# Key tiles normalised eight at a time, with the inverse roots taken by Ln and Exp instead of Sqrt and a reciprocal

### Which function is being tuned?

```python
z   = layernorm(x)                       # per token, D = 1024, eps 1e-5
out = gelu(z)
k   = out / max(norm(out), 1e-12)        # unit vectors
ema_sim = k @ (ema / norm(ema))
seq_sim = max over earlier tokens s < t of k[t] @ k[s]     # first token: ema_sim
fam = w * seq_sim + (1 - w) * ema_sim
x1  = x + out * (1 - alpha + alpha * exp(-tau * fam))
z2  = layernorm(x1)
y   = x1 + z2 @ W.T + lora(z2) / 16      # lora: 8 experts of rank 16 under a softmax gate
```

### What was edited?

The groups of four become pairs of groups: the statistics of eight tiles, one pass of roots for all eight, eight gelus and sums of squares, one more pass of roots, then the eight scalings with their four slots. Each root and reciprocal becomes Ln on ScalarE followed by Exp with scale -0.5 on ScalarE, in the scheduler's set "lnexp" where it was "gelu". Tiles, buffers and all other operations stay.

```diff
--- before.py
+++ after.py
@@ -537,39 +537,53 @@
             sraw16[:, m:m + 1], colbuf[:, cbuf, 0:n], axis=AX),
             reads=[("colbuf", cbuf)], writes=[("sraw", m)])
 
-    def keygroup(gi, t0, n):
-        g2 = gi % 2
-        tiles = order[t0: t0 + n]
-        for i, tid in enumerate(tiles):
-            emit_key_tile(gi, i, tid, (GS * gi + i) % 10)
-        p.op("scalar", lambda e, g2=g2: e.activation(
-            rtmp8[:, g2, :].unsqueeze(2), mvg[:, g2, :, 1:2], AF.Sqrt, bias=constf[:, 0:1]),
-            reads=[("mv", g2, i) for i in range(GS)] + [("constf",)],
-            writes=[("rtmp8", g2)], cost=310.0, act_set="gelu")
-        p.op("vector", lambda e, g2=g2: e.reciprocal(
-            rstd8[:, g2, :], rtmp8[:, g2, :]),
-            reads=[("rtmp8", g2)], writes=[("rstd8", g2)], cost=200.0)
-        p.op("vector", lambda e, g2=g2: e.scalar_tensor_tensor(
-            mb8[:, g2, :].unsqueeze(2), mvg[:, g2, :, 0:1], -1.0,
-            rstd8[:, g2, :].unsqueeze(2), ALU.mult, ALU.mult),
-            reads=[("rstd8", g2)] + [("mv", g2, i) for i in range(GS)],
-            writes=[("mb8", g2)], cost=160.0)
-        for i, tid in enumerate(tiles):
-            emit_key_tile_b(gi, i, tid, (GS * gi + i) % 10)
-        p.op("vector", lambda e, g2=g2: e.tensor_scalar(
-            ss8[:, g2, :], ss8[:, g2, :], 1e-24, None, ALU.max),
-            reads=[("ss", g2, i) for i in range(GS)],
-            writes=[("ss", g2, i) for i in range(GS)])
-        p.op("scalar", lambda e, g2=g2: e.activation(
-            rtmp8[:, g2, :], ss8[:, g2, :], AF.Sqrt),
-            reads=[("ss", g2, i) for i in range(GS)], writes=[("rtmp8", g2)],
-            cost=310.0, act_set="gelu")
-        p.op("vector", lambda e, g2=g2: e.reciprocal(
-            inv8[:, g2, :], rtmp8[:, g2, :]),
-            reads=[("rtmp8", g2)], writes=[("inv8", g2)], cost=200.0)
-        for j in range(n // 2):
-            emit_key_tile_c(gi, 2 * j, tiles[2 * j], (t0 + 2 * j) % 10)
-            emit_key_tile_c(gi, 2 * j + 1, tiles[2 * j + 1], (t0 + 2 * j + 1) % 10)
+    def keypair(pi):
+        t0 = 8 * pi
+        tiles = order[t0: t0 + 8]
+        allmv = [("mv", g2, i) for g2 in (0, 1) for i in range(GS)]
+        allss = [("ss", g2, i) for g2 in (0, 1) for i in range(GS)]
+        for idx, tid in enumerate(tiles):
+            emit_key_tile(2 * pi + idx // 4, idx % 4, tid, (t0 + idx) % 10)
+        p.op("scalar", [
+            lambda e, g2=g2: e.activation(
+                rtmp8[:, g2, :].unsqueeze(2), mvg[:, g2, :, 1:2], AF.Ln,
+                bias=constf[:, 0:1])
+            for g2 in (0, 1)],
+            reads=allmv + [("constf",)],
+            writes=[("rtmp8", 0), ("rtmp8", 1)], cost=620.0, act_set="lnexp")
+        p.op("scalar", [
+            lambda e, g2=g2: e.activation(
+                rstd8[:, g2, :], rtmp8[:, g2, :], AF.Exp, scale=-0.5)
+            for g2 in (0, 1)],
+            reads=[("rtmp8", 0), ("rtmp8", 1)],
+            writes=[("rstd8", 0), ("rstd8", 1)], cost=620.0, act_set="lnexp")
+        p.op("vector", [
+            lambda e, g2=g2: e.scalar_tensor_tensor(
+                mb8[:, g2, :].unsqueeze(2), mvg[:, g2, :, 0:1], -1.0,
+                rstd8[:, g2, :].unsqueeze(2), ALU.mult, ALU.mult)
+            for g2 in (0, 1)],
+            reads=[("rstd8", 0), ("rstd8", 1)] + allmv,
+            writes=[("mb8", 0), ("mb8", 1)], cost=320.0)
+        for idx, tid in enumerate(tiles):
+            emit_key_tile_b(2 * pi + idx // 4, idx % 4, tid, (t0 + idx) % 10)
+        p.op("vector", lambda e: e.tensor_scalar(
+            ss8[:, :, :], ss8[:, :, :], 1e-24, None, ALU.max),
+            reads=allss, writes=allss)
+        p.op("scalar", [
+            lambda e, g2=g2: e.activation(rtmp8[:, g2, :], ss8[:, g2, :], AF.Ln)
+            for g2 in (0, 1)],
+            reads=allss, writes=[("rtmp8", 0), ("rtmp8", 1)],
+            cost=620.0, act_set="lnexp")
+        p.op("scalar", [
+            lambda e, g2=g2: e.activation(
+                inv8[:, g2, :], rtmp8[:, g2, :], AF.Exp, scale=-0.5)
+            for g2 in (0, 1)],
+            reads=[("rtmp8", 0), ("rtmp8", 1)],
+            writes=[("inv8", 0), ("inv8", 1)], cost=620.0, act_set="lnexp")
+        for j in range(4):
+            gi = 2 * pi + (2 * j) // 4
+            emit_key_tile_c(gi, (2 * j) % 4, tiles[2 * j], (t0 + 2 * j) % 10)
+            emit_key_tile_c(gi, (2 * j + 1) % 4, tiles[2 * j + 1], (t0 + 2 * j + 1) % 10)
             qk_slot((t0 + 2 * j) // 2)
 
 
@@ -628,10 +642,8 @@
             rstd16[:, m:m + 1], rtmp16[:, m:m + 1], AF.Exp, scale=-0.5),
             reads=[("rtmp16", m)], writes=[("rstd16", m)], cost=300.0, act_set="lnexp")
 
-    t0 = 0
-    for gi, n in enumerate([GS] * (NTILE // GS)):
-        keygroup(gi, t0, n)
-        t0 += n
+    for pi in range(NTILE // (2 * GS)):
+        keypair(pi)
 
     for g4 in range(4):
         gates_batch(g4)
```

### What does the profiler show before the change?

The page is one execution under the profiler, slowest core; times in us unless marked ns, Lnnn a source line. Parts: engine busy times, 40 slices in busy tenths (PEclk is TensorE's granted clock), DMA queues, the critical chain, the costliest instruction groups (busy, mean ns, idle before and its releaser), DMA issues.

```text
span 396.4 us, 5516 instructions; the slowest of 8 cores (390.7 to 396.5 us)
## 1 busy us (share of the span) xinstructions
PE 242.9 (61%) x1732; PEld 135.0 (34%) x1762; DVE 231.4 (58%) x553; ACT 148.4 (37%) x238; POOL 60.7 (15%) x38
## 2 busy tenths in 40 slices
PE   0100000257474677688778858888878588897791
PEld 0000000155143344355334534444435344444440
DVE  0222164645765858545765754439889796877523
ACT  1100028655675371731460182122453344233410
POOL 0000000733243404115022103300000000000000
PEclk9999999999698899999899998999989999998995
DMA  7957400326060603203203121232330222022222
GB/s 180 334 184 203 154 18 0 112 100 211 3 206 7 207 7 107 86 21 107 106 2 106 22 85 15 93 108 106 107 97 11 107 107 107 13 95 107 107 107 107
DMA packets 11665, 39.30 MB, mean 99 GB/s; under 512 B 1259, under 2 KB 2283, under 8 KB 11636
## 3 DMA queue, kind: packets, MB, share of 16 engines
q1 hardware_dynamic: 6528, 25.17, 18.4%
q10 hardware_dynamic: 5108, 13.78, 10.6%
HBM read 30.55 MB, written 8.39 MB: 98 GB/s over the span
## 4 chain that ended last, share of the span: by engine, by line
PE 36%; DVE 19%; ACT 16%; issue 16%; DMA 10%; DVEq 1%; ACTq 0%; SPq 0%
PE ps L507 19%; DMA xbuf<-wt 5%; PE ps L684 4%; PE ps L687 4%; ACT xbuf L422 4%; ACT h L422 3%; PE ps L455 3%; ACT L422 3%; DVE colbuf L528 2%; DVE st L411 2%; DVE kT L461 2%; PE ps L678 2%; PE ps L657 2%; DMA ztile<-ema 2%; DMA xbuf<-x 2%
## 5 line engine op out<-in xcount | busy, mean ns | idle before, releaser
L507 PE MATMUL ps<-kT 128*128 128x512 bf16 (+3 forms) x622 | 135.1, 368 | 37.5 <-ACT kT L465 14.1
L507 PEld LDWEIGHTS ps<-kT 128*128 128x128 bf16 x640 | 53.8, 102 | 83.7 <-issue 45.8
L455 PE MATMUL ps<-identb,ktok 128*128 128x128 bf16 x256 | 21.7, 234 | 69.8 <-POOL ktok L446 52.0
L528 DVE TENSOR_REDUCE colbuf<-ps 128x1 f32<-128x512 f32 (+3 forms) x80 | 47.4, 604 | 17.5 <-PE ps L514 9.0
L446 POOL TENSOR_TENSOR ktok<-h,inv 128x1024 bf16<-128x1024 f32 x16 | 30.3, 1893 | 157.8 <-DVE inv L567 130.5
L465 ACT CAST kT<-ps 128x512 bf16<-128x512 f32 x32 | 18.6, 582 | 81.7 <-PE ps L455 75.3
L684 PE MATMUL ps<-wTb,kT 128*128 128x512 bf16 x123 | 48.0, 390 | 1.8 <-DVE rinv L704 1.0
L687 PE MATMUL ps<-wTb,kT 128*128 128x512 bf16 x125 | 48.5, 388 | 0.4 <-issue 0.2
L455 PEld LDWEIGHTS ps<-identb,ktok 128*128 128x128 bf16 x256 | 17.2, 105 | 72.7 <-issue 71.5
L446 POOL TENSOR_TENSOR ktok<-xbuf,inv 128x1024 bf16<-128x1024 f32 x16 | 30.3, 1893 | 38.6 <-PE ps L455 38.6
L461 DVE CAST kT<-ps 128x512 bf16<-128x512 f32 x32 | 22.0, 686 | 23.2 <-PE ps L455 23.2
(11 more groups left out here) (100 smaller groups left out, 292.8 us busy)
## 6 DMA issues: line engine op xcount, KB each, us to landing
xbuf<-x SPq DMA_DIRECT2D x16, 1024.0 KB, 5.5
xbuf<-x ACTq DMA_DIRECT2D x8, 1024.0 KB, 4.9
y<-h SPq DMA_DIRECT2D x8, 1024.0 KB, 4.0
xbuf<-wt ACTq DMA_DIRECT2D x8, 512.0 KB, 4.5
xbuf<-ut ACTq DMA_DIRECT2D x1, 512.0 KB
xbuf<-vp ACTq DMA_DIRECT2D x1, 512.0 KB
xbuf<-gw ACTq DMA_DIRECT2D x1, 32.0 KB
identb<-ident ACTq DMA_DIRECT2D x1, 32.0 KB, 7.3
```

What stands on the lines that cost most here:

```text
L455: fns.append(lambda e, c=c, ps=ps: e.matmul(ps[:, (c % 4) * 128:(c % 4) * 128 + 128], ktok[:, buf, c * 128:(c + 1) * 128], ident[:, :], st ...
L507: fns.append(lambda e, c=c, pt=pts[bi], off=off, W=W, iswin=iswin: e.matmul(pt[:, 0:W], kT[:, c, 128 * m:128 * m + 128], kT[:, c, off:off ...
L528: p.op("vector", lambda e, pt=pts[bi], W=W, ci=cb_idx: e.reduce_max(colbuf[:, cbuf, ci:ci + 1], pt[:, 0:W], axis=AX), reads=[ptoks[bi]], w ...
```

### How long did it take before?

| | |
|---|---|
| median of 3 runs | 398.9 us (397.91 to 398.96) |
| the profiled execution | 398.03 us |
| its span, slowest core | 396.4 us (cores 390.7 to 396.5) |
| TensorE / VectorE / ScalarE / GpSimd busy | 242.9 / 231.4 / 148.4 / 60.7 us |
| table loads on ScalarE in the key tiles | 8 at L422, 8 at L563, 1 at L545 |
| load of two x tiles, issue to landing | 5.5 us median (16 of them) |
| the chain that ended last | TensorE 36%, VectorE 19%, ScalarE 16%, issue 16%, DMA 10% |
| TensorE busy, 80 to 260 us | 136.0 us |

### What was predicted before the run?

From 50 to about 205 us the key tiles were taken as latency-bound, GpSimd waiting for inverse norms and TensorE for GpSimd. Fourth eight 8 us late, 4 us given back: 398.9 + 8 - 4 = about 403 us, range 391 to 413.

### What happened to the run time?

Change in run time: +3.8%.

The changed kernel is slower: a ratio of 1.0379 to the kernel before (95% interval 1.0348 to 1.0411), that is 413.3 us where the kernel before takes 398.2 us. Executions in which the cores of a die ran at a lower clock than usual (430 us) are left out of the ratio. The profiled execution took 412.37 us, with a span of 410.7 us on its slowest core, 14.3 us more than before.

The account below looks back on a forecast made before the run.

Parts of the forecast that it names:

- lost prefetch: Key tiles: the ring of ten holds only two of the next eight tiles; the other six wait for the sixth scaling.
- Some 11.5 us of table loads is saved and spent on lost prefetch: Key tiles: about half of 16 table loads and the one at the start go, 9 x 1.28 = 11.5 us of ScalarE.
- The first scaling near 80 us, the second eight near 120 us: GpSimd's first scaling starts near 80 us instead of 68.6, after statistics and gelus of eight tiles; second pair near 120.
- the first turn: Time for one eight key tiles, from scalings to the next eight's inverse norms: about 39 to 41 us.
- The second turn about 42 us, the third near 52 us, so the fourth eight begin 8 us late: Key tiles: second and third pairs start near 120 and 162 us, the fourth near 214 us, 8 us late.
- the forecast's chain: Between eights: six scalings 11.4 us, load 5.5, statistics and roots 4, table load, gelus and squares 15.5, second load and roots 2.5.
- The work of TensorE covers the chain in the third turn: Third pair: its slots keep TensorE busy some 50 us, covering the chain, where before it took 60.1 us.
- The statistics start when their data lands: Between eights: after the last load (5.5 us) come just two tiles of statistics and the roots, 4 us.
- All gelus end over 25 us sooner, the gates and second layer norms run under the last slots and give back 4 us: Kernel's end: gelus finish over 25 us sooner, so gates and second layer norms move under the last slots, perhaps 4 us.
- the rival way, 15 us given back: VectorE's feed-forward work moves under the last four slots in full: 15 us instead of 4, about 392 us; faster 0.33.
- The roots themselves were given no term beyond the table loads: Key tiles: the prediction's saving was the table loads, some 11.5 us of ScalarE; it gave Ln and Exp no separate term.

### Why was the prediction wrong?

The direction and the kind of cause were right, the size was not: 403 us were forecast (391 to 413) and 413.3 us came.

**The main cause.** Handling eight key tiles as one unit costs about 21 us; the Ln and Exp roots that came with it save 5 to 6. With the roots alone, in groups of four, the kernel took 392.3 us (ratio 0.9842). With the roots and only the first eight tiles together it took 399.4 us (1.0020), with the first eight in fours and the other 24 in eights 407.0 us (1.0182), with all in eights 413.3 us (1.0379). So some 7 us are the later first scaling, and some 13.5 us are paid afterwards at the boundaries between eights. With eights and the old Sqrt and reciprocal it took 418.1 us (1.0503). Of the boundary cost, 7.7 us went when the query tiles were kept out of the ring of input buffers (ratio 1.0186); the same edit with groups of four changed nothing that can be told (0.9816 against 0.9842), so most or all of these 7.7 us are lost prefetch and not a gain of the edit in general (the two intervals leave room for up to 4 us of that).

**Step by step.**

- *Some 11.5 us of table loads is saved and spent on lost prefetch.* The profile shows eight loads in the key tiles where there were 17, as forecast, and 13.1 us less of ScalarE, with one more load gone at the gates. The number of loads did not set the time: the kernel with the roots alone keeps 16 of them in the key tiles and is 21 us faster than the changed one.
- *The first scaling near 80 us, the second eight near 120 us.* Right: 80.1 and 120.4 us. The statistics of eight tiles, eight gelus and four squares in front of the first scaling were sized well, and so was the first turn (40.3 us, about 40 forecast), in which VectorE did wait for the loads.
- *The second turn about 42 us, the third near 52 us, so the fourth eight begin 8 us late.* This step failed. The turns took 48.9 and 58.1 us, and the fourth eight began at 227.3 us, 21.4 us late. Two terms were too small. The six scalings that free the buffers were put at 6 x 1.9 = 11.4 us, but GpSimd has two output buffers and waits for the transposes, and TensorE does these between products that grow with the slot: six scalings took 13.5 us in the first eight (80.1 to 93.7), 18.4 in the second (120.4 to 138.7) and 22.7 in the third (169.2 to 191.9). And behind the last load, two tiles of statistics (2.4 us) were counted; in the third turn all eight stood in a row there, 197.65 to 207.8 us, which is 10.2 us. Third turn by the trace: 22.7 for the scalings + 5.8 until the row of statistics begins + 10.2 + 1.5 for the roots + 17.7 + 0.2 = 58.1 us, where the forecast's chain was 11.4 + 5.5 + 4 + 15.5 + 2.5 = 38.9 us. Of the 19.2 us between them the scalings make 11.3 and the statistics 8.1. In the second turn the scalings make 7.0 of 10 us.
- *The work of TensorE covers the chain in the third turn.* It does not: the chain of 58.1 us is the longer one, with TensorE busy for 45.8 us of it. A cover was claimed by comparing TensorE's 50 us with a chain that had been sized without TensorE in it, while the scalings wait for that same engine.
- *The statistics start when their data lands.* In the first turn they nearly do, in the third they do not. There the last load landed at 197.1 us, and its two tiles had their statistics only at 204.8 us, behind six others; the first two of these had been asked for at 161.3 us. In the run with the query tiles outside the ring the last loads were issued by 126.7 us and the statistics began at 184.9 us with no wait in front: their place in VectorE's fixed stream held them. That part of the loss stayed, and the run was 13.7 us above the roots alone (1.0186 - 0.9842, x 398.5). How much of these 13.7 us is the order, and how much the longer pass of eight gelus, no run separates.
- *All gelus end over 25 us sooner, the gates and second layer norms run under the last slots and give back 4 us.* The last two stretches gave back 7.2 us, near the forecast by luck. The last gelu ended at 222.1 us instead of 237.1, 15 us sooner. The time from the last similarity product to the end fell from 115.1 to 112.1 us, and the fourth eight took 4.2 us less. Little feed-forward work moved, though: by the last similarity product VectorE had updated four slots of `h` (x plus the gated gelus) in both kernels, and had taken the second statistics of four slots instead of three. In the fourth eight TensorE was idle for 6.4 us instead of 12.3, with no boundary between two groups in the middle of it. The first gates came at 244.5 us instead of 267.7, but only two slots of `h` followed at once (245.3 us), and the next at 283.7 us. The statistics of the first two came at 285.1 us, with no wait in front, 37 us after their data was there: again the built order. By the code there is one more bound, not tested: the feed-forward part writes its transposed input over the columns of `kT` (the transposed keys) that the last slot still reads; its first cast came at 295.2 us, with the last group of products running from 295.0 us. So the rival way, 15 us given back, did not come; what held it is read from these rows and was not tested by a run.
- *The roots themselves were given no term beyond the table loads.* They were worth 6.3 us in groups of four and 4.9 us in eights. Two loads (2.6 us) explain less than half; the rest fell in the third eight tiles (53.8 us instead of 60.2) and was not traced to one wait.

### What carries over to other kernels?

Making a stage's batch larger to save a fixed cost on one engine (here 1.28 us a table load) trades that cost for the latency of the whole batch, once at the start and again at each boundary where buffers, sized for the smaller batch, are not free. When the length of such a turn is summed, the resources that the buffer release waits for have to be in it: here a scaling of 1.9 us recurred every 3.8 us, because its output buffers were emptied by the busiest engine. In a kernel whose order is fixed when it is built, look also at where an operation stands in its engine's stream: eight tiles of statistics in one row made the last two wait for 7.7 us behind the others. And when a change is two things at once, take them apart first: one half of this one was 6 us faster than the kernel before.

### What did the runs show of the hardware?

A switch of ScalarE's table costs the load and no more in these traces. In the kernel before, a cast that ended at 92.97 us is followed by the load at 92.99 and by the gelu at 94.28 us:

```profile
92.38 0.59 ACT L465 CAST kT<-ps 128x512 bf16<-128x512 f32 x1 [0.33 <-PE ps L455]
92.99 1.28 ACT L422 ACT_TABLE_LOAD   x1
94.28 1.24 ACT L422 ACTIVATE xbuf<-xbuf,mb,rstd 128x1024 f32<-128x1024 f32 x1
```

The Trainium skill, "ScalarE: Activation LUTs", section "What ACT_TABLE_LOAD costs", gives 1283 ns for the load, which the trace confirms to the digit, and a drain of some 1.4 us on top, which it does not show: from the end of the cast to the gelu are 1.31 us. The same page's section "Table sets: the hidden batching unit" advises to batch activations by set. It holds for the pairing of Ln with Exp, which share a set: with them in groups of four, the load in front of the first root and the one at the gates (L545 and L598 of the kernel before) are gone. It does not hold as a reason to enlarge the batch: with ten loads fewer in all the kernel was 15 us slower.

TensorE's granted clock fell while the engine stood idle. In the second stretch of the changed kernel it was 0.76 (a mix of the 1.2 and 2.4 GHz levels), and 0.87 in that of the kernel before. In the changed kernel it was 1.00 from 107 to 110 us and 0.50 from 114 to 122 us (the 1.2 GHz level); TensorE stood idle from 109.0 to 117.9 us. Eight transposes took 1.01 us behind this wait of 8.9 us, and 0.61 us ahead of it:

```profile
108.41 0.61 PE L455 MATMUL ps<-identb,ktok 128*128 128x128 bf16 x8 [1.38 <-ACT kT L465]
117.88 1.01 PE L455 MATMUL ps<-identb,ktok 128*128 128x128 bf16 x8 [8.87 <-ACT kT L465]
```

The wait just in front does not tell it by itself: the eight transposes at 84.38, 86.55 and 88.71 us took 1.01 us each behind waits of 1.2 us. TensorE had been busy for only 1.0 us in the 80 us before. The records give its granted clock as 1.00 there, though the same transposes took 1.01 us at a granted clock of 0.50 and 0.61 us at 1.00 later on. So a 1.00 early in this trace is not to be taken for the high level.

How much of the second turn's 7.1 us more than before is the clock stays open: no run here took it apart from the waits.
